# Attention phase: normalising one group ahead, scores directly behind the projections, and an opening that loads in order of use

## The chip, the cores and the metric

The kernel runs on one NeuronCore of one Trainium2 chip. Five engines work side by side and meet only at semaphores: TensorE (PE in the rows; PEld is its weight load), VectorE (DVE), ScalarE (ACT), GpSimd (POOL) and SyncE (SP), which here only issues loads and stores. The metric is the device time of one execution in microseconds (us), lower is better.

## The reference, cut to what matters

Sixty-four images of 3 x 96 x 96 are cut into 36 patches, projected to 256 features, and given a class token, so each image is 37 rows. Two layers follow, each an attention with a residual and a mixture of experts. Layer 0 uses a gated delta-rule attention. Layer 1, whose kernel phase is changed here most, is in short:

```python
x  = layernorm(h)                       # h = output of layer 0, 37 rows an image
q, k, v = x @ Wq + bq, x @ Wk + bk, x @ Wv + bv     # 16 heads of 16
p  = softmax(causal(q @ k.T / 4))
h  = h + (p @ v) @ Wo + bo
xr = layernorm(h)
logits = xr @ w_gate + b_gate           # 8 experts, the best one is taken
out = h + prob[best] * expert[best](xr)
```

## The kernel before, in words

Everything is float32. Three images make a group of 111 rows, and 22 groups cover the 64 images. The program is five phases, one behind the other, each with its own semaphores and an order written out by hand for each engine: the delta-rule attention of layer 0 (`delta_phase`, 0 to about 2350 us), its mixture, the attention of layer 1 (`attention_phase`, about 2770 to 3305 us), its mixture, and the output.

**The opening.** In `delta_phase`, SyncE issues 28 loads one after the other (lines 218 to 236): the first patches `xin`, the patch weights `wlin`, `h1` and `addend`; then twenty small constants that all count into one semaphore, `w_const`; then the big weights, `wqkv` (two loads), `wgate` and `wout`; and last a store of zeros into `lanes_in`, which counts `zeroed`. TensorE, ScalarE and VectorE wait for the whole of `w_const` before they begin, and GpSimd waits for `w_const` and for `zeroed` (lines 284 to 286). The first work is `tokens` (L417), a layer norm on VectorE whose reciprocal square root is one GpSimd instruction (L294), a turn by TensorE (L423, L441's input `xnT`), and then the projections with `wqkv` (L441).

**The attention phase.** `run_steps` (L1545) calls `step(k, p, t)` for k = 0 to 23, twenty of them in a loop of ten turns. p is k modulo 2 and picks one of two buffers of each tile. A step holds the front of group k (merge of `h_in` and `y_in` into `hcur`, layer norm to `xn`, turn, q, k, v, scores, mask, maximum, shift, exponential), the back of group k - 1 (turn of the exponentials `S`, times v, division by the sums `yv`, turn, times `wo`, residual, second layer norm to `xrow`) and the routing of group k - 2 (turn of `xrow`, logits `lg`, the best expert `hot`, ranks by two products of `hot`, row numbers `slot`, and an indirect store on GpSimd). In the old order each engine does this in a step:

- TensorE: turn `S` of k - 1 (L1632, four blocks, each behind its exponential), turn `xn` and `xrow` (L1619), q, k, v (L1650, L1654), probabilities times v (L1664), logits (L1672), scores (L1684), turn `yv`, ranks (L1698, L1699), `wo` (L1704).
- VectorE: merge and layer norm of k (L1769 to L1773), sums of k - 1 (L1780), q and v out of PSUM (L1787, L1791), `yv` (L1796), the expert choice (L1804 to L1128), mask and maximum of the four blocks (L1815, L1818), `prob` and the slots (L1822 to L1864), residual and second layer norm (L1835 to L1846).
- GpSimd: the power for the first norm, `hb` = `hcur` + bias (L1592), four shifts of `S` by the maximum (L1595), the power for the second norm, the indirect store.
- ScalarE: copies of what TensorE turned, k out of PSUM (L1729), exponentials (L1741).

The merge of group k thus stands behind the whole tail of step k - 1 on VectorE, and TensorE's turn of `xn` behind it.

## Time and profile before

| | |
|---|---|
| median of 3 runs | 3598.04 us (3597.0 to 3600.23) |
| the profiled execution | 3596.66 us, its span 3594.9 us |
| PE busy | 3062.1 us (85%) |
| PEld busy | 2838.4 us (79%) |
| DVE busy | 1849.5 us (51%) |
| ACT busy | 1597.9 us (44%) |
| POOL busy | 1410.9 us (39%) |
| mean granted TensorE clock | 0.864 |

The span runs from the first to the last instruction of the execution; 1.8 us lie around it. The shares are averages over five phases with different limits, so they say little of one phase. In the page's 40 slices of 90 us, the first shows PE at 3 tenths (the opening), slices 32 to 37 are the attention phase, and PEclk falls to 6 and 5 tenths there. What a change in a phase is worth has to be read from the timeline of that phase: which engine idles, and who releases it.

### The profile page before, as it was taken

The page shows a single profiled execution, that of the slowest core. Times are in us where ns is not written, and L with a number is a line of the kernel's source. Part 1 is how long each engine was busy: PE and PEld are TensorE (multiplying, and loading weights), DVE is VectorE, ACT ScalarE, POOL GpSimd, SP SyncE. Part 2 cuts the span into 40 slices and gives each one's busy share as a digit, 9 for nine tenths or more (in the row PEclk, how much of TensorE's full clock was granted, in tenths as well). Part 3 has the DMA queues.
Part 4 walks back from the last instruction along what each step waited for, and adds up shares of the span by engine and source line. Part 5 has one row for each costly group of instructions (what it writes and reads, how often), then busy time and mean ns, then how long its engine had stood idle before and what let it go on. Part 6 is the DMA issues. An engine that isn't in the chain of part 4 may idle for free. (4 is left out here: it accounts for less than half of the span.)

```text
span 3594.9 us, 70116 instructions
## 1 busy us (share of the span) xinstructions
PE 3062.1 (85%) x22484; PEld 2838.4 (79%) x22484; DVE 1849.5 (51%) x6759; ACT 1597.9 (44%) x3725; POOL 1410.9 (39%) x2502
## 2 busy tenths in 40 slices
PE   3899998889999889999988899867996888886796
PEld 2789888888888888898888888857995766765685
DVE  3665566656556565655666665522331666665001
ACT  2455555565555556555555655522331222222342
POOL 1555544545544454554445455510110233222011
PEclk8898999998999998989999999878998666665898
DMA  3000000000000000000000000007884000000787
GB/s 140 18 18 21 9 20 20 14 17 18 20 9 20 20 14 17 18 20 9 20 20 14 17 18 16 17 9 285 330 330 164 14 15 14 13 15 10 266 308 242
DMA packets 200074, 231.93 MB, mean 65 GB/s; under 512 B 144990, under 2 KB 174823, under 8 KB 185675
## 3 DMA queue, kind: packets, MB, share of 16 engines
q1 hardware_dynamic: 189483, 218.67, 19.0%
q0 software_dynamic: 10528, 12.47, 1.2%
q8 instruction: 33, 0.54, 0.1%
q14 instruction: 30, 0.25, 0.0%
HBM read 198.19 MB, written 32.82 MB: 64 GB/s over the span
## 5 line engine op out<-in xcount | busy, mean ns | idle before, releaser
L885 DVE SCALAR_TENSOR_TENSOR d_y<-d_bank,d_taps,d_y 128x102 f32<-128x102 f32 (+2 forms) x3696 | 941.7, 319 | 580.4 <-ACT d_y L731 565.9
L441 PE MATMUL d_bank<-d_xnT,d_wqkv 128*128 128x111 f32 x4928 | 665.9, 290 | 21.2 <-ACT d_xnT L724 15.7
L441 PEld LDWEIGHTS d_bank<-d_xnT,d_wqkv 128*128 128x128 f32 x4928 | 638.0, 206 | 37.6 <-ACT d_xnT L724 19.4
L731 ACT ACTIVATE d_y<-d_bank,d_taps 128x111 f32<-128x111 f32 x1232 | 332.6, 359 | 255.1 <-PE d_bank L441 251.2
L788 ACT ACTIVATE d_C<-d_bank 111x512 f32<-111x512 f32 x396 | 231.9, 597 | 327.6 <-PE d_bank L562 154.4
L1354 PE MATMUL m_bank<-m_xT,m_w 128*128 128x128 f32 x2592 | 303.4, 278 | 1.1 <-ACT m_xT L1386 1.1
L1354 PEld LDWEIGHTS m_bank<-m_xT,m_w 128*128 128x128 f32 x2592 | 298.7, 194 | 2.0 <-issue 1.9
L355 POOL TENSOR_TENSOR d_V<-d_KQ 128x148 f32<-128x148 f32 x396 | 165.1, 449 | 335.7 <-ACT d_KQ L745 330.2
L309 POOL TENSOR_TENSOR d_dj<-d_dj,d_g_gt 96x26 f32<-96x26 f32 (+12 forms) x572 | 249.9, 437 | 44.8
L306 POOL TENSOR_TENSOR d_g_gt<-d_dj 96x26 f32<-96x26 f32 (+12 forms) x572 | 235.8, 412 | 45.3 <-DMA d_dj<-lanes_in 2.2
L1364 PE MATMUL m_bank<-m_w,m_hid 128*128 128x256 f32 x864 | 197.5, 382 | 19.2 <-ACT m_hid L1398 15.5
L1325 POOL TENSOR_TENSOR m_carrier<-m_ones 1x1 f32<-1x1 f32 x54 | 9.9, 184 | 502.1 <-DVE m_yo L1468 502.1
L1595 POOL TENSOR_TENSOR a_S<-a_S,a_mx 111x444 f32<-111x444 f32 x88 | 81.7, 928 | 319.1 <-DVE a_mx L1818 319.1
L469 PEld LDWEIGHTS d_bank<-d_ones,d_V 128*111 128x111 f32 x1056 | 155.4, 245 | 56.1 <-POOL d_V L355 56.1
L1364 PEld LDWEIGHTS m_bank<-m_w,m_hid 128*128 128x128 f32 x864 | 159.9, 190 | 43.1 <-ACT m_hid L1398 19.0
L469 PE MATMUL d_bank<-d_ones,d_V 128*111 128x1 f32 x1056 | 155.3, 280 | 45.2 <-POOL d_V L355 45.2
L517 PEld LDWEIGHTS d_bank<-d_KQ 128*111 128x111 f32 x1056 | 159.5, 201 | 11.7 <-issue 10.6
L534 PE MATMUL d_bank<-d_Y,d_N 111*111 111x111 f32 x1056 | 166.3, 331 | 2.0 <-ACT d_di L763 1.9
L517 PE MATMUL d_bank<-d_KQ 128*111 128x148 f32 x1056 | 167.1, 318 | 0.7 <-DVE d_PTC L964 0.7
L534 PEld LDWEIGHTS d_bank<-d_Y,d_N 111*111 111x111 f32 x1056 | 155.0, 241 | 2.5 <-issue 2.0
L776 ACT ACTIVATE d_gs<-d_bank 111x512 f32<-111x512 f32 x44 | 26.2, 597 | 267.7 <-PE d_bank L596 267.7
L745 ACT ACTIVATE d_KQ<-d_y 128x444 f32<-128x444 f32 x176 | 129.9, 758 | 33.4 <-DVE d_y L885 32.9
(242 smaller groups left out, 5665.1 us busy)
## 6 DMA issues: line engine op xcount, KB each, us to landing
m_w<-in_m0w SPq DMA_DIRECT2D x27, 2048.0 KB
m_w<-in_m1w SPq DMA_DIRECT2D x54, 1024.0 KB
m_w<-in_m0w SPq DMA_DIRECT2D x27, 1024.0 KB
d_xin<-in_x SPq DMA_DIRECT2D x22, 333.0 KB, 2.9
d_wqkv<-in_wqkv SPq DMA_DIRECT2D x2, 3584.0 KB
m_xr<-sorted_x SPq DMA_DIRECT2D x54, 128.5 KB, 5.5
d_dj<-lanes_in SPq DMA_DIRECT2D x22, 294.0 KB, 4.9
lanes_out<-d_di SPq DMA_DIRECT2D x22, 294.0 KB, 2.5
```

Of the source, the lines that this page charges most:

```text
L306: ch.link(pool.tensor_tensor(prod, bc(lanes[:, k + 1:BLK, k], 2, k), bc(lanes[:, k, 0:k], 1, rows), ALU.mult))
L309: ch.link(pool.tensor_tensor(lanes[:, k + 1:BLK, 0:k], lanes[:, k + 1:BLK, 0:k], prod, ALU.add))
L355: ins = pool.tensor_tensor(squares[:, m, hh:hh + 4, i:MICRO:NH], k_, k_, ALU.mult)
L441: ins = pe.matmul(conv_bank(k)[:, j * ROWS:(j + 1) * ROWS], wqkv[:, c, blk * 128:(blk + 1) * 128], xnT[:, c, :], start=c == 0, stop=c == D ...
L469: ins = pe.matmul(bank[7][0:MICRO, at:at + 1], squares[:, m, hh, :], ones[:, :], start=True, stop=True)
L517: ins = pe.matmul(bank[4 + q][0:MICRO, j * GRAM:(j + 1) * GRAM], KQ[:, m, h0 + j, 0:MICRO], KQ[:, m, h0 + j, :], start=True, stop=True)
L534: ins = pe.matmul(bank[2 + i % 2][0:MICRO, j * MICRO:(j + 1) * MICRO], N[:, m, HT * b + j, :], Y[:, m, HT * b + j, :], start=True, stop=True)
L731: ins = act.activation(y[:, k % 3, j, :], conv_bank(k)[:, j * ROWS:(j + 1) * ROWS], ACT.Copy, scale=taps[:, 4 * ORDER[k] + j, TAPS - 1:TAPS])
L788: act.activation(to, bank[b + (2 if stage == 2 else 0)][0:MICRO, :].rearrange("p (h c) -> p h c", h=HT), ACT.Copy).then_inc(s[("e_ready", ...
L885: ins = dve.scalar_tensor_tensor(yv, pv, taps[:, 4 * ORDER[k] + j, TAPS - 1 - sh:TAPS - sh], yv, ALU.mult, ALU.add)
L1354: ins = pe.matmul(bank[f % 4][:, part * SLOTS:(part + 1) * SLOTS], w1[:, b, c, col:col + 128], xT[:, b, c, :], start=c == 0, stop=c == DC - 1)
L1364: ins = pe.matmul(bank[4 + b][:, 0:D], hid[:, b, f, :], w2[:, b, f, :], start=f == 0, stop=f == FB - 1)
```

## The change

**Opening.** The loads are issued in another order, `w_const` is split, and the waits move. `ident` counts into `w_tok`; `dtb`, `negA`, `rbias`, `taps` and `wab` count into a new `w_early`; `wqkv` stands right behind these, the other fourteen constants behind `wqkv`, then the store of zeros, `wgate` and `wout`. The waits for `w_const` and `zeroed` go from the start of each engine's program to the first instruction that needs them.

```diff
-        for t, n in ((wab, "wab"), (wrt, "wrt"), (taps, "taps"), (ident, "ident"), (above, "above"),
+        sync.dma_start(ident[:, :], a["ident"]).then_inc(s["w_tok"], 16)
+        for t, n in ((dtb, "dtb"), (negA, "alog"), (rbias, "rbias")):
+            sync.dma_start(t[:, :], a[n].partition_broadcast(ROWS)).then_inc(s["w_early"], 16)
+        for t, n in ((taps, "taps"), (wab, "wab")):
+            sync.dma_start(t[:, :, :], a[n]).then_inc(s["w_early"], 16)
+        for c in range(DC):
+            sync.dma_start(wqkv[:, c, :], a["wqkv"][:, c, :]).then_inc(s["w_qkv"], 16)
+        for t, n in ((wrt, "wrt"), (above, "above"),
                      (s_gt, "s_gt"), (s_le, "s_le"), (up_to, "up_to"), (after, "after"), (causal, "causal"),
                      (spread, "spread"), (countdown, "countdown"), (before, "before"), (sub_step, "sub_step"),
                      (row_number, "row_number"), (rmsw, "rmsw")):
             sync.dma_start(t[tuple(slice(None) for _ in t.shape)], a[n]).then_inc(s["w_const"], 16)
-        for t, n in ((dtb, "dtb"), (negA, "alog"), (rbias, "rbias")):
-            sync.dma_start(t[:, :], a[n].partition_broadcast(ROWS)).then_inc(s["w_const"], 16)
         sync.dma_start(tri[:, :, :].rearrange("p j i -> p (j i)"), a["tri"].partition_broadcast(LANES))\
             .then_inc(s["w_const"], 16)
-        for c in range(DC):
-            sync.dma_start(wqkv[:, c, :], a["wqkv"][:, c, :]).then_inc(s["w_qkv"], 16)
+        sync.wait_ge(s["consts"], OPEN + 5)
+        sync.dma_start(lanes_in, PT[0:LANES].rearrange("p m h t -> p (m h t)")[:, 0:BLK * BLK]).then_inc(s["zeroed"], 16)
         sync.dma_start(wgate[:, :, :], a["wgate"]).then_inc(s["w_gate"], 16)
         sync.dma_start(wout[:, :, :], a["wout"]).then_inc(s["w_out"], 16)
-        sync.wait_ge(s["consts"], OPEN + 5)
-        sync.dma_start(lanes_in, PT[0:LANES].rearrange("p m h t -> p (m h t)")[:, 0:BLK * BLK]).then_inc(s["zeroed"], 16)
...
         pool.dma_start(taken[:, :], a["regions"]).then_inc(s["scattered"], 16)
-        pool.wait_ge(s["w_const"], OPEN + W_CONST)
         pool.wait_ge(s["consts"], OPEN + 5)
-        pool.wait_ge(s["zeroed"], OPEN + 16)
...
+                        if not solve:
+                            pool.wait_ge(s["w_const"], OPEN + W_CONST)
+                            pool.wait_ge(s["zeroed"], OPEN + 16)
                         pool.tensor_tensor(g_gt[:, :, :], bc(g[:, :], 2, T), bc(s_gt[:, :], 1, H), ALU.mult)\
                             .then_inc(s["gt_ready"], 1)
                         pool.tensor_tensor(g_le[:, :, :], bc(g[:, :], 2, T), bc(s_le[:, :], 1, H), ALU.mult)\
...
-        pe.wait_ge(s["w_tok"], OPEN + 48)
-        pe.wait_ge(s["w_const"], OPEN + W_CONST)
+        pe.wait_ge(s["w_tok"], OPEN + 64)
         pe.wait_ge(s["consts"], OPEN + 5)
...
             pe.wait_ge(s["ab_read"], OPEN + n * 2 + 2)
+            if not solve:
+                pe.wait_ge(s["w_const"], OPEN + W_CONST)
```

The order of SyncE's issues, first around `wqkv` before the change (`dtb`, `negA`, `rbias` and `tri` are constants, `lanes_in` the zeros):

```order
L228 DMA d_dtb<-in_dtb 111x8
L228 DMA d_negA<-in_alog 111x8
L228 DMA d_rbias<-in_rbias 111x8
L229 DMA d_tri<-in_tri 96x756
L232 DMA d_wqkv<-in_wqkv 128x7168 x2
L233 DMA d_wgate<-in_wgate 128x2048
L234 DMA d_wout<-in_wout 128x2048
L236 DMA lanes_in<-d_PT 96x784
```

and then the start of the list after it:

```order
L219 DMA d_xin<-in_x 128x666
L220 DMA d_wlin<-in_wlin 128x1536
L221 DMA d_h<-in_pos 111x256
L222 DMA d_addend<-in_rowadd 111x256
L223 DMA d_ident<-in_ident 128x128
L225 DMA d_dtb<-in_dtb 111x8
L225 DMA d_negA<-in_alog 111x8
L225 DMA d_rbias<-in_rbias 111x8
L227 DMA d_taps<-in_taps 128x224
L227 DMA d_wab<-in_wab 128x64
L229 DMA d_wqkv<-in_wqkv 128x7168 x2
L234 DMA d_wrt<-in_wrt 128x16
```

`wqkv` stood behind twenty constants and now stands behind five of them and `ident`.

**Attention phase.** VectorE merges and normalises group k + 1 inside step k, behind v (`first_statistics`, `first_normed`); the second layer norm gets tiles of its own (`hout`, `st2`, `mv2`, `ve2`, `rstd2`). The four mask blocks become two and two, with the expert choice and `yv` between them. TensorE turns `xn` at the start of the step, does the scores straight behind v, then the logits, the product with v, the ranks, and last the turn of `yv` and `wo`. The ranks go into bank 1 beside the logits. `hb` on GpSimd stands at the start of a step. ScalarE's exponentials are also two and two. Steps 20 and 21 come out of the loop, since step 21 has no group to follow.

```diff
         step(0, 0, 0, back=False, route=False)
         step(1, 1, 0, route=False)
-        with eng.Fori(1, GROUPS // 2) as half:
+        with eng.Fori(1, GROUPS // 2 - 1) as half:
             step(2 * half, 0, half)
             step(2 * half + 1, 1, half)
+        step(GROUPS - 2, 0, GROUPS // 2 - 1)
+        step(GROUPS - 1, 1, GROUPS // 2 - 1, follow=False)
         step(GROUPS, 0, GROUPS // 2, front=False)
...
+
+        def step(k, p, t, front=True, back=True, route=True, follow=True):
             g = k
             if front:
-                pool.wait_ge(s["var_ready"], OPEN + g + 1)
-                pool.tensor_tensor(rstd[p][:, :], ve[p][:, :], nhalf[:, :], ALU.pow).then_inc(s["rstd_ready"], 1)
-
+                pool.wait_ge(s["merged"], OPEN + g + 1)
+                if not (isinstance(k, int) and k < 2):
+                    pool.wait_ge(s["h_ready"], OPEN + g - 1)
                 pool.tensor_tensor(hb[p][:, :], hcur[p][:, :], bo[:, :], ALU.add).then_inc(s["hb_ready"], 1)
+            if front and follow:
+                first_norm(k + 1, 1 - p)
+            if front:
                 for c in range(AC):
                     pool.wait_ge(s["max_ready"], OPEN + g * AC + c + 1)
                     pool.tensor_tensor(S[p][:, c], S[p][:, c], bc(mx[p][:, 4 * c:4 * c + 4], 2, ROWS), ALU.subtract)\
...
-        def step(k, p, t, front=True, back=True, route=True):
+        def step(k, p, t, front=True, back=True, route=True, follow=True):
             f, b, r = k, k - 1, k - 2
+            if front:
+                pe.wait_ge(s["xn_ready"], OPEN + f + 1)
+                if back:
+                    pe.wait_ge(s["v_ready"], OPEN + f)
+                turned(bank[0], xn[p]).then_inc(s["xt_full"], 1)
             if back:
                 for c in range(AC):
                     pe.wait_ge(s["exp_done"], OPEN + b * AC + c + 1)
@@ -1633,17 +1660,11 @@
                                            ident[0:ROWS, 0:ROWS])
                     ins.then_inc(s["pt_full"], 1)
             if front:
-                pe.wait_ge(s["xn_ready"], OPEN + f + 1)
-                if back and not (isinstance(k, int) and k < 3):
-                    pe.wait_ge(s["slot_ready"], OPEN + r)
-                turned(bank[0], xn[p]).then_inc(s["xt_full"], 1)
-            if route:
-                pe.wait_ge(s["xrow_ready"], OPEN + r + 1)
-                turned(bank[3], xrow[p]).then_inc(s["x2t_full"], 1)
-            if front:
                 pe.wait_ge(s["xt_ready"], OPEN + f + 1)
                 if route and not (isinstance(k, int) and k < 3):
-                    pe.wait_ge(s["lg_read"], OPEN + r)
+                    pe.wait_ge(s["slot_ready"], OPEN + r)
+                if back and not (isinstance(k, int) and k < 2):
+                    pe.wait_ge(s["yt_ready"], OPEN + b)
...
+            if route:
+                pe.wait_ge(s["xrow_ready"], OPEN + r + 1)
+                turned(bank[3], xrow[p]).then_inc(s["x2t_full"], 1)
+            if front:
+                pe.wait_ge(s["q_ready"], OPEN + f + 1)
+                pe.wait_ge(s["k_ready"], OPEN + f + 1)
+                if back:
+                    pe.wait_ge(s["pt_ready"], OPEN + b * AC + AC)
+                for c in range(AC):
+                    for j in range(4):
+                        ins = pe.matmul(bank[4 + j][0:ROWS, c * ROWS:(c + 1) * ROWS], qT[p][32 * j:32 * j + 32, c, :],
+                                        kT[p][32 * j:32 * j + 32, c, :], start=True, stop=True)
+                        if c == AC - 1:
+                            ins.then_inc(s["s_full"], 1)
+            if route:
+                pe.wait_ge(s["x2t_ready"], OPEN + r + 1)
+                if front:
+                    pe.wait_ge(s["q_ready"], OPEN + f + 1)
+                for c in range(DC):
+                    ins = pe.matmul(bank[1][0:ROWS, 0:E], xrT[p][:, c, :], wg[:, c, :], start=c == 0,
+                                    stop=c == DC - 1)
+                ins.then_inc(s["lg_full"], 1)
...
+                pe.wait_ge(s["hot_ready"], OPEN + r + 1)
+                pe.matmul(bank[1][0:ROWS, E:2 * E], before[:, :], hot[p][:, :], start=True, stop=True)
+                pe.matmul(bank[1][0:ROWS, 2 * E:3 * E], all_ones[:, :], hot[p][:, :], start=True, stop=True)\
+                    .then_inc(s["rank_full"], 1)
...
+            if front:
+                for c in range(2):
+                    act.wait_ge(s["shifted"], OPEN + f * AC + c + 1)
+                    act.activation(S[p][:, c], S[p][:, c], ACT.Exp).then_inc(s["exp_done"], 1)
+            if route:
...
+        def first_statistics(g, q, t):
+            ch = Chain(dve, s["front_chain"], 2, g)
+            dve.wait_ge(s[f"loaded{q}"], OPEN + 32 * t + 32)
+            if not (isinstance(g, int) and g < 2):
+                dve.wait_ge(s["hb_ready"], OPEN + g - 1)
+            dve.tensor_tensor(hcur[q][:, :], h_in[q][:, :], y_in[q][:, :], ALU.add).then_inc(s["merged"], 1)
+            dve.wait_ge(s["merged"], OPEN + g + 1)
+            statistics(ch, st[q], mv[q], ve[q], hcur[q][:, :], s["var_ready"])
+
+        def first_normed(g, q):
+            dve.wait_ge(s["rstd_ready"], OPEN + g + 1)
+            if not (isinstance(g, int) and g < 2):
+                dve.wait_ge(s["xt_full"], OPEN + g - 1)
+            dve.tensor_scalar(xn[q][:, :], hcur[q][:, :], mv[q][:, 0:1], rstd[q][:, :], ALU.subtract, ALU.mult)\
+                .then_inc(s["xn_ready"], 1)
...
+            def masked(cs):
+                for c in cs:
+                    dve.wait_ge(s["s_full"], OPEN + k * AC + c + 1)
+                    dve.tensor_tensor(S[p][:, c], bank[4 + c][0:ROWS, 0:4 * ROWS].rearrange("p (h k) -> p h k", h=4),
+                                      bc(mask[:, :], 1, 4), ALU.add).then_inc(s["masked"], 1)
+                    dve.wait_ge(s["masked"], OPEN + k * AC + c + 1)
+                    dve.tensor_reduce(mx[p][:, 4 * c:4 * c + 4], S[p][:, c], AX.X, ALU.max).then_inc(s["max_ready"], 1)
...
                 dve.tensor_tensor(v[p][:, :], bank[0][0:ROWS, 0:D], bv[:, :], ALU.add).then_inc(s["v_ready"], 1)
+            if front and follow:
+                first_statistics(k + 1, q, t + p)
+                first_normed(k + 1, q)
+            if front:
+                masked(range(0, 2))
+            if route:
+                rt = Chain(dve, s["route_chain"], ROUTE_LINKS, k - 2)
+                dve.wait_ge(s["lg_full"], OPEN + k - 1)
+                dve.tensor_tensor(lg[p][:, :], bank[1][0:ROWS, 0:E], bg[:, :], ALU.add).then_inc(s["lg_read"], 1)
...
+            if front:
+                masked(range(2, AC))
```

TensorE, one whole step before (`a_S` the exponentials, `a_xn` the normalised rows, `a_v,a_PT` the product with v, `a_kT,a_qT` the scores, `a_hot` the ranks, which stand behind the turn of `S`):

```order
L1619 MATMUL a_bank<-a_ident,a_xn 128x111 x2
L1619 MATMUL a_bank<-a_ident,a_xrow 128x111 x2
L1650 MATMUL a_bank<-a_xnT,a_wq 128x111 x8
L1650 MATMUL a_bank<-a_xnT,a_wk 128x111 x8
L1654 MATMUL a_bank<-a_wv,a_xnT 111x256 x2
L1664 MATMUL a_bank<-a_v,a_PT 111x16 x16
L1672 MATMUL a_bank<-a_wg,a_xrT 111x8 x2
L1684 MATMUL a_bank<-a_kT,a_qT 111x111 x16
L1619 MATMUL a_bank<-a_ident,a_yv 128x111 x2
L1698 MATMUL a_bank<-a_hot,a_before 111x8
L1699 MATMUL a_bank<-a_hot,a_all_ones 111x8
L1704 MATMUL a_bank<-a_wo,a_yT 111x256 x2
```

and after, in the first step behind the loop, without the last row, which is `wo`:

```order
L1641 MATMUL a_bank<-a_ident,a_xn 128x111 x2
L1659 MATMUL a_bank<-a_ident,a_S 111x111 x16
L1671 MATMUL a_bank<-a_xnT,a_wq 128x111 x8
L1671 MATMUL a_bank<-a_xnT,a_wk 128x111 x8
L1675 MATMUL a_bank<-a_wv,a_xnT 111x256 x2
L1641 MATMUL a_bank<-a_ident,a_xrow 128x111 x2
L1687 MATMUL a_bank<-a_kT,a_qT 111x111 x16
L1696 MATMUL a_bank<-a_wg,a_xrT 111x8 x2
L1707 MATMUL a_bank<-a_v,a_PT 111x16 x16
L1713 MATMUL a_bank<-a_hot,a_before 111x8
L1714 MATMUL a_bank<-a_hot,a_all_ones 111x8
L1641 MATMUL a_bank<-a_ident,a_yv 128x111 x2
```

The turn of `xn` has moved ahead of that of `S`, the scores from behind the logits to ahead of them, and the ranks ahead of the turn of `yv`.

VectorE before, from the sums of group k - 1 to the routing:

```order
L1780 TENSOR_REDUCE a_sums<-a_S 111x4 x4
L1782 RECIPROCAL a_rinv<-a_sums 111x16
L1787 TENSOR_SCALAR a_qT<-a_bank,a_bq 128x111 x4
L1791 TENSOR_TENSOR a_v<-a_bank,a_bv 111x256
L1796 TENSOR_TENSOR a_yv<-a_bank,a_rinv 111x256
L1804 TENSOR_TENSOR a_lg<-a_bank,a_bg 111x8
L1807 TENSOR_REDUCE a_gx<-a_lg 111x1
```

and after, from q on, where it fills the place between v and the masks (`a_hcur` to `a_xn` belong to group k + 1; rows with ISA or REGISTER_ALU set up a wait):

```order
L1823 TENSOR_SCALAR a_qT<-a_bank,a_bq 128x111 x4
L1827 TENSOR_TENSOR a_v<-a_bank,a_bv 111x256
L1781 ISA
L1784 TENSOR_TENSOR a_hcur<-a_h_in,a_y_in 111x256
L1785 REGISTER_ALU
L1772 BN_STATS a_st<-a_hcur 111x6
L73 ISA
L1774 MEMSET a_ve 111x1
L1775 BN_AGGR a_mv<-a_st 111x2
L73 REGISTER_ALU
L1777 TENSOR_SCALAR a_ve<-a_mv 111x1
L1792 TENSOR_SCALAR a_xn<-a_hcur,a_mv,a_rstd 111x256
```

`yv` no longer follows v; five instructions of the next group's layer norm, with the merge ahead of them, do, and two mask blocks and the expert choice come before `yv`.

## Rows read from the trace of the kernel before

**Rows 1.** Instruction groups, 2750 to 3400 us: busy, mean ns | idle before, releaser.

```profile
L1787 DVE TENSOR_SCALAR a_qT<-a_bank,a_bq 128x111 f32<-128x111 f32 x88 | 23.2, 326 | 58.2 <-PE a_bank L1650 58.2
...
L1791 DVE TENSOR_TENSOR a_v<-a_bank,a_bv 111x256 f32<-111x256 f32 x22 | 9.3, 424 | 38.0 <-PE a_bank L1654 38.0
...
L1796 DVE TENSOR_TENSOR a_yv<-a_bank,a_rinv 111x256 f32<-111x256 f32 x22 | 9.3, 425 | 59.9 <-PE a_bank L1664 59.9
```

**Rows 2.** The line of the merge, L1769: durations, first and last start.

```profile
L1769 DVE TENSOR_TENSOR a_hcur<-a_h_in,a_y_in x22: 415/425/426, 2773.8 to 3266.7; 111x256 f32<-111x256 f32 x22
```

**Rows 3.** Timeline of VectorE, one step: start, duration, what [idle before <-releaser].

```profile
3006.69 2.17 DVE L1780 TENSOR_REDUCE a_sums<-a_S 111x4 f32<-111x444 f32 x4
...
3011.69 1.05 DVE L1787 TENSOR_SCALAR a_qT<-a_bank,a_bq 128x111 f32<-128x111 f32 x4 [2.55 <-PE a_bank L1650]
...
3014.41 0.42 DVE L1791 TENSOR_TENSOR a_v<-a_bank,a_bv 111x256 f32<-111x256 f32 x1 [1.67 <-PE a_bank L1654]
...
3017.45 0.42 DVE L1796 TENSOR_TENSOR a_yv<-a_bank,a_rinv 111x256 f32<-111x256 f32 x1 [2.62 <-PE a_bank L1664]
...
3019.16 0.61 DVE L1815 TENSOR_TENSOR a_S<-a_bank,a_mask 111x444 f32<-111x444 f32 x1
...
3023.88 0.15 DVE L1822 TENSOR_REDUCE a_gx<-a_ex 111x1 f32<-111x8 f32 x1
...
3027.30 0.41 DVE L1846 TENSOR_SCALAR a_xrow<-a_hcur,a_mv,a_rstd 111x256 f32<-111x256 f32 x1 [0.35 <-POOL a_rstd L1600]
...
3027.75 0.43 DVE L1769 TENSOR_TENSOR a_hcur<-a_h_in,a_y_in 111x256 f32<-111x256 f32 x1
...
3029.73 0.82 DVE L1773 TENSOR_SCALAR a_xn<-a_hcur,a_mv,a_rstd 111x256 f32<-111x256 f32 x1 [0.69 <-POOL a_rstd L1590]
```

**Rows 4.** Timeline of TensorE, the same step.

```profile
3007.90 3.75 PE L1650 MATMUL a_bank<-a_xnT,a_wq 128*128 128x111 f32 x16
...
3011.45 2.06 PE L1650 MATMUL a_bank<-a_xnT,a_wk 128*128 128x111 f32 x16
...
3014.21 3.20 PE L1664 MATMUL a_bank<-a_v,a_PT 111*111 111x16 f32 x32
...
3018.85 0.63 PE L1619 MATMUL a_bank<-a_ident,a_yv 111*128 111x111 f32 x2
...
3020.08 2.03 PE L1704 MATMUL a_bank<-a_wo,a_yT 128*111 128x256 f32 x4
...
3022.09 4.62 PE L1632 MATMUL a_bank<-a_ident,a_S 111*111 111x111 f32 x16
```

**Rows 5.** Timelines of ScalarE and GpSimd, the same step.

```profile
3025.00 0.57 ACT L1741 ACTIVATE a_S<-a_S 111x444 f32<-111x444 f32 x1 [0.61 <-POOL a_S L1595]
...
3029.68 0.71 POOL L1592 TENSOR_TENSOR a_hb<-a_hcur,a_bo 111x256 f32<-111x256 f32 x1
```

**Rows 6.** Busy time by stretch (PE, PEld, DVE, ACT, POOL), granted clock, DMA, GB/s.

```profile
3018.70:3019.70 1.00, 1.00 (x11) 0.68 (x5) 0.93 (x4) 0.19 (x2) 0.00 (x0) 0.50 0.00 0
```

**Rows 7.** Timelines of the opening: TensorE, GpSimd, the load queue.

```profile
28.77 4.33 PE L417 MATMUL d_bank<-d_wlin,d_xin 128*111 128x256 f32 x12 [28.77 <-DMA d_tri<-in_tri]
...
54.65 5.94 PE L441 MATMUL d_bank<-d_xnT,d_wqkv 128*128 128x111 f32 x32 [0.54 <-ACT d_xnT L724]
...
63.85 0.76 PE L457 MATMUL d_bank<-d_blog,d_spread 111*111 111x24 f32 x6 [1.09 <-DVE d_sp L895]
...
52.40 0.57 POOL L294 TENSOR_TENSOR d_rstd<-d_ve,d_nhalf 111x1 f32<-111x1 f32 x1 [46.27 <-DMA lanes_in<-d_PT]
...
7.24 0.40 SPq L218 DMA_DIRECT2D d_xin<-in_x  x1
```

**Rows 8.** DMA issues of the opening, 0 to 120 us.

```profile
d_wqkv<-in_wqkv SPq DMA_DIRECT2D x2, 3584.0 KB
...
lanes_in<-d_PT SPq DMA_DIRECT2D x1, 294.0 KB, 24.4
```

**Rows 9.** Busy time by stretch, as rows 6, in the opening.

```profile
30.00:40.00 10.00, 3.10 (x10) 1.99 (x9) 1.18 (x5) 0.00 (x0) 0.00 (x0) 0.76 1.00 421
```

143 lines of the change are left out of this document (51 added, 92 removed).

## The prediction

> **What bounds the kernel now.** I read the page's slices first: two places stand out, the opening, where TensorE works a third of the first 90 us, and the attention phase, where its clock is low. Then the timelines of all engines in both.
>
> In the attention phase the merges of 22 groups start from 2773.8 to 3266.7 us [rows 2], so a step takes 492.9 / 21 = 23.5 us; the steady step of the timeline takes 23.8. The group view shows VectorE idle ahead of q, v and `yv` for 58.2 + 38.0 + 59.9 = 156.1 us [rows 1], each time for TensorE. In the one step that is 2.55 + 1.67 + 2.62 = 6.84 us [rows 3], so VectorE's own chain is 23.8 - 6.8 = 17.0 us. TensorE in its turn has nothing from the end of the last turned block, 3022.09 + 4.62 = 3026.7 [rows 4], until `xn` ends at 3029.73 + 0.82 = 3030.55 [rows 3]: 3.8 us. So neither engine is the bound; they take turns. The loop is `xn`, projections, v times probabilities, `yv`, routing, masks, second norm, merge, `xn`. The clock adds to it: q takes 3.75 us and k, the same sixteen matmuls, 2.06 [rows 4], and after the scores the granted clock is 0.50, which is 1.2 of 2.4 GHz [rows 6].
>
> In the opening, TensorE begins at 28.77 when `tri`, the last constant, lands, and the projections start at 54.65, because the first norm's GpSimd instruction waits until 52.40 for the store of zeros [rows 7]. That store landed 24.4 us after its issue, behind `wqkv` and the rest [rows 8].
>
> **The opening, worked out.** Afterwards GpSimd no longer waits for the zeros, and `wqkv` is the late one. About 1.6 MB (by the shapes in the code) and twice 3584 KB, 7.3 MB [rows 8], stand up to its end: 8.9 MB. At the 421 GB/s that the queue reached when it had large loads [rows 9] this takes 21 us. The first issue is at 7.24 [rows 7], data flow from about 9.5, so `wqkv` is there at 30.5 to 31. The tokens are done long before: their loads are the first 1.3 of the 8.9 MB, there by about 16 (an estimate from the same rate and the pace of issue), tokens 4.3 us [rows 7], norm and turn some 4 more, 24. Projections start at 31.5 instead of 54.65: 23 us less. Bounds: 25 if the early issues pack better, 17 if the fourteen small loads, now issued while `wqkv` flows, share its engines. What has moved behind `wqkv` is needed next by `betas`, 9.2 us after the first projection (63.85 - 54.65) [rows 7], at 40.7. With the others, the fourteen constants were issued and landed between 9 and 28.77 before [rows 7] and have now from 12 to 40.7; if they come late, TensorE and GpSimd stand for the difference, within the bound of 17.
>
> **The attention step, worked out.** Time from the end of `yv`, called Y (before: 3017.87). Take first VectorE behind Y: two masks, half of 3019.16 to 3023.88, 2.36; slots, second norm and `xrow` 3023.88 to 3027.75, 3.87 [rows 3]; sums 2.45 with the reciprocal (3006.69 to 3011.69 less 2.55 idle). It is free for q at Y + 8.7.
>
> TensorE: the ranks and the turn of `yv` took 1.23 together before `wo` (3018.85 to 3020.08) [rows 4]. The ranks may start when `hot` is there, 0.4 before Y, so the turn ends at about Y + 1.1; ScalarE's copy to Y + 1.5; `wo` 2.03, Y + 3.5; the turn of `xn`, which has long been ready, Y + 4.0. The last exponential ends 1.6 us behind the last mask (3025.57 against 3023.9) [rows 3, 5], so at Y + 4.0, and the four blocks of `S` no longer come one by one behind the exponentials. Sixteen matmuls at the low clock are 3.55 by q's pace (3.75 less the last one's overhang) instead of 4.62 [rows 4]: Y + 7.6. Then q. TensorE has by then worked since Y + 1.5 with no gap, where before it had 3.8 us of idleness ahead, so I take the clock as risen here, though it rose only during q before: q 2.06, k and v 2.76 (3011.45 to 3014.21) [rows 4], in PSUM at Y + 12.5. q at 9.7 is later than VectorE's 8.7, but v decides.
>
> From v VectorE goes on alone: v 0.42; merge to `xn` 2.80 before (3027.75 to 3030.55), now 2.39, since the 0.82 of `xn` stood beside GpSimd's `hb` (3029.68 to 3030.39), while the like `xrow` alone took 0.41 [rows 3, 5], and `hb` now comes at the start of the step; two masks 2.36 (logits and scores took 1.44 together, 3017.41 to 3018.85 [rows 4], so the scores are there first); expert choice 1.29 (3017.87 to 3019.16) [rows 3]; `yv` 0.42. TensorE needs a turn, 0.5, these 1.44 and the product with v, 3.20 [rows 4], 5.2 us after v, covered by VectorE's 6.5. One cost is new: the small instructions of the expert choice now stand beside GpSimd's shift of the second block. I add 0.5 us; bounds 0 and 0.9, for the shift took 0.93.
>
> In the rows, `xn` is twice as long beside GpSimd as its like alone [rows 3, 5]. The Trainium skill ("SBUF — State Buffer", section "SBUF: two separate sides") says that VectorE and GpSimd share one pair of ports as an exclusive lock, held for a whole instruction. The trace agrees. By that rule the expert choice could stand until the shift ends, which is the upper of my two bounds and would make the step 0.4 us longer.
>
> Sum: 12.5 + 0.42 + 2.39 + 2.36 + 1.29 + 0.5 + 0.42 = 19.9 us instead of 23.8, 3.9 less. Twenty steps have the full form; the first ones gain part of it and the tail, steps 22 and 23, keeps its order, so I count 20.5: 80 us. What hides the rest: the loads of a group are still issued two steps ahead; `hb`, the power and the indirect store on GpSimd stand behind each other with no one waiting for the store; the second waits for the banks (`slot_ready`, `yt_ready`) are met by Y + 4. What is late next is v. The two steps taken out of the loop cost nothing that I can see (0 to 2 us).
>
> Total: 3596.7 - 23 - 80 = 3493.7 us against the profiled execution's own time (span 3594.9 and 1.8 around it). The median of the runs lies 1.4 above that execution: 3495.
>
> **The rivals.**
> - *Cold q (A).* The turns of `S` do not lift the clock, and it rises, as now, towards the end of q. Then q 3.75, v at Y + 7.6 + 3.75 + 2.76 = 14.1, step 21.5, 2.3 less: 3596.7 - 23 - 47 = 3527. For it: before, `S` was turned and the clock stayed low [rows 4, 6]. Against: those turns came in four pieces behind the exponentials.
> - *VectorE alone bounds (B).* The clock stays high through `wo` and `S`: `wo` half of 2.03, `S` at k's pace 2.06, v at Y + 9.6, when VectorE has just done q. The step is its chain, 17.0 - 0.4 + 0.5 = 17.1; 6.7 less, 137 us: 3437. Against: the product with v and the waits behind it are where the clock fell before.
> - *The opening gives nothing (C).* The constants behind `wqkv` or the weights themselves arrive no earlier than needed before: 3596.7 - 80 = 3517. For it: many small packets, whose landing no row shows under load. Against: `wqkv` is in the middle of the old queue by bytes, and 2 MB of gate and output weights were ahead of the zeros.
> - *Slower (D).* TensorE stays at 1.2 GHz through the whole step, since the busy stretches are cut by waits for q and k. Then q and k 3.75 each and v 2.0 like `wo`: v at Y + 17.1. A turn 0.5, scores and logits twice 1.44, the product with v twice 3.20, `yv` 0.42: 27.3. The step is 3.5 longer, 72 us, less 23: 3646. It decides from a step above 23.8 + 23 / 20.5 = 24.9 us on. Against: TensorE is busier in the new step than in the old one, and the old one had about 7 us at the full clock, from k (3011.45) to 3018.70 [rows 4, 6].
>
> **How the numbers follow.** My forecast 0.55 (its own range 3470 to 3515), A 0.22, B 0.10, C 0.08, D 0.05. The range reaches over A, with the bound of 17 us in the opening, and to B: 3437 to 3550; outside stay D and the far sides of A and B. Two tenths of a per cent is 7 us, about what a measurement can tell from no change. All cases but D are faster; of D's neighbourhood 0.02 falls within 7 us: faster 0.94, same 0.02, slower 0.04.
>
> **What would show it.** Projections with `wqkv` at 31.5, idle until then for a load. Merges 19.9 us apart over 20 steps; VectorE's idleness ahead of `yv` gone, ahead of v 1.3 to 2 us and ahead of q near 1 us; q in 2.1 us; `xn` in 0.41; TensorE's 3.8 us ahead of `xn` gone. A granted clock still 0.50 during q is A; 0.50 throughout is D; a step of 17 with no idleness on VectorE is B. Wrong altogether if VectorE waits for `lg`, `rank_full` or `wo`, which I count as early.

## The result, and the profile after

The changed kernel takes 3486.3 us (median of 4 runs, 3477.69 to 3497.89), the kernel before in the same comparison 3599.14: a ratio of 0.9674, 95% interval 0.9642 to 0.9706. The prediction was 3495 with its own range 3470 to 3515. The profiled execution has a span of 3488.6 us where that of before had 3594.9, 106.3 less. Its busy times, from the page, part 1 (engine, us, share of the span, instructions):

```profile
PE 3002.0 (86%) x22484; PEld 2807.9 (80%) x22484; DVE 1847.4 (53%) x6759; ACT 1599.3 (46%) x3725; POOL 1408.3 (40%) x2502
```

VectorE, ScalarE and GpSimd are busy as long as before within 3 us. TensorE is busy 60 us less, although it does the same matmuls: 80 us less in the attention phase (434.8 from 2770 to 3310 us before, 354.6 from 2770 to 3190 after), and 20 more in the other phases. Of the 80, 35 lie in the turns of `S` (95.2 to 60.4), which no longer come one by one behind the exponentials, and 34 in q (82.2 to 47.8), which ran mostly at 1.2 GHz before. The mean granted clock is 0.883 instead of 0.864.

Where the time went, from the first start of the instruction that begins each stage, in us:

| stage begins | before | after | difference |
|---|---|---|---|
| token projection | 28.8 | 15.7 | -13.1 |
| first projections with `wqkv` | 54.65 | 35.6 | -19.0 |
| first key sums of the delta phase | 89.1 | 75.1 | -14.0 |
| third group's token projection | 197.6 | 189.1 | -8.5 |
| last group's token projection | 2192.6 | 2190.4 | -2.2 |
| first merge of the attention phase | 2773.8 | 2772.9 | -0.9 |
| last `xrow` of the attention phase | 3304.8 | 3186.5 | -118.3 |
| last mixture phase, first rows | 3343.4 | 3225.6 | -117.8 |
| output written | 3578.3 | 3471.5 | -106.8 |

So the attention phase carries the whole gain of this execution, 531.0 to 413.6 us, 117.4 less. Of the opening's 19 us, 0.9 are left 2.7 ms later, and the last mixture phase, which the change does not touch, is 11 us longer (234.9 to 245.9). Neither of the last two was foreseen. They need the experiments.

The line of the merge answers to [rows 2] (durations in ns, first and last start, forms):

```profile
L1784 DVE TENSOR_TENSOR a_hcur<-a_h_in,a_y_in x22: 414/415/426, 2772.9 to 3144.9; 111x256 f32<-111x256 f32 x22
```

(3144.9 - 2772.9) / 21 = 17.7 us a step against 23.5; the steps settle into a repeating 17.6, 19.0, 18.1, mean 18.2. The group view of VectorE, 2700 to 3400 us, answers to [rows 1]:

```profile
L1823 DVE TENSOR_SCALAR a_qT<-a_bank,a_bq 128x111 f32<-128x111 f32 x88 | 22.1, 314 | 11.2 <-PE a_bank L1671 11.2
...
L1792 DVE TENSOR_SCALAR a_xn<-a_hcur,a_mv,a_rstd 111x256 f32<-111x256 f32 x22 | 9.5, 432 | 15.0 <-POOL a_rstd L1602 15.0
...
L1827 DVE TENSOR_TENSOR a_v<-a_bank,a_bv 111x256 f32<-111x256 f32 x22 | 9.3, 425 | 29.8 <-PE a_bank L1675 29.8
...
L1846 DVE TENSOR_TENSOR a_yv<-a_bank,a_rinv 111x256 f32<-111x256 f32 x22 | 9.2, 418 | 3.4 <-PE a_bank L1707 3.4
```

Idle ahead of q, v and `yv`: 11.2 + 29.8 + 3.4 = 44.4 us where it was 156.1. What is left lies mainly ahead of v, 1.35 us a step. The timeline of VectorE from one `yv` to the next gives the two parts of a step that the prediction works with:

```profile
2968.57 0.42 DVE L1846 TENSOR_TENSOR a_yv<-a_bank,a_rinv 111x256 f32<-111x256 f32 x1
...
2980.73 0.43 DVE L1827 TENSOR_TENSOR a_v<-a_bank,a_bv 111x256 f32<-111x256 f32 x1 [1.60 <-PE a_bank L1675]
...
2987.54 0.42 DVE L1846 TENSOR_TENSOR a_yv<-a_bank,a_rinv 111x256 f32<-111x256 f32 x1
```

The first `yv` ends at Y = 2968.99, so Y to v takes 11.74 us, and v to the end of the next `yv`, at 2987.96, takes 7.23. The timeline of TensorE over the same step, to set beside [rows 4]; its last row is from the next step:

```profile
2970.54 2.05 PE L1723 MATMUL a_bank<-a_wo,a_yT 128*111 128x256 f32 x4 [0.45 <-ACT a_yT L1760]
2972.38 0.58 PE L1641 MATMUL a_bank<-a_ident,a_xn 111*128 111x111 f32 x2
2972.76 3.20 PE L1659 MATMUL a_bank<-a_ident,a_S 111*111 111x111 f32 x16
2975.74 2.30 PE L1671 MATMUL a_bank<-a_xnT,a_wq 128*128 128x111 f32 x16
2977.88 1.95 PE L1671 MATMUL a_bank<-a_xnT,a_wk 128*128 128x111 f32 x16
2979.67 1.03 PE L1675 MATMUL a_bank<-a_wv,a_xnT 128*111 128x256 f32 x4
...
2981.05 1.05 PE L1687 MATMUL a_bank<-a_kT,a_qT 32*111 32x111 f32 x32 [0.16 <-issue]
...
2982.44 3.27 PE L1707 MATMUL a_bank<-a_v,a_PT 111*111 111x16 f32 x32
2987.68 0.54 PE L1713 MATMUL a_bank<-a_hot,a_before 111*111 111x8 f32 x2 [1.98 <-DVE a_hot L1138]
...
2991.72 2.59 PE L1659 MATMUL a_bank<-a_ident,a_S 111*111 111x111 f32 x16
```

`xn` is turned straight behind `wo` with nothing to wait for, and the four blocks of `S` in one piece in 3.20 us, where before they took 4.62 and were followed by 3.8 us of idleness. The granted clock (first number behind the five engines; 0.50 is 1.2 GHz, 1.00 is 2.4 GHz) says why q is no longer slow:

```profile
2973.00:2975.00 2.00, 2.00 (x13) 2.00 (x13) 1.54 (x8) 1.40 (x3) 0.75 (x2) 0.50 0.00 0
2975.00:2977.00 2.00, 2.00 (x15) 2.00 (x13) 2.00 (x5) 1.11 (x3) 1.96 (x2) 0.63 0.00 0
2977.00:2979.00 2.00, 2.00 (x21) 2.00 (x19) 1.36 (x6) 0.00 (x0) 0.17 (x1) 1.00 0.22 36
...
2993.00:2995.00 2.00, 2.00 (x19) 2.00 (x18) 1.49 (x5) 1.73 (x4) 1.78 (x3) 0.87 0.00 0
```

In this step the clock rises from 1.2 to 2.4 GHz during q (0.63 in its stretch). In the next one it rises already during the turns of `S` (0.87), which then take 2.59 us, and q 1.95.

The opening answers to [rows 7]:

```profile
35.61 6.37 PE L445 MATMUL d_bank<-d_xnT,d_wqkv 128*128 128x111 f32 x32 [11.57 <-DMA d_wqkv<-in_wqkv]
...
47.73 1.20 PE L463 MATMUL d_bank<-d_blog,d_spread 111*111 111x24 f32 x6 [3.57 <-DMA d_tri<-in_tri]
```

The projections no longer wait for the norm behind the zeros but for the weights, and `betas`, which waited for VectorE before, now waits for a load.

### The profile page after: what moved, and what is told of

It is laid out like the page before. It is cut to its first block and busy times, and to the rows that moved or that the text cites. A ratio compares the mean times of both kernels' runs of the same rounds, so it can differ in the third digit from the quotient of the medians.

```text
span 3488.6 us, 70054 instructions
## 1 busy us (share of the span) xinstructions
PE 3002.0 (86%) x22484; PEld 2807.9 (80%) x22484; DVE 1847.4 (53%) x6759; ACT 1599.3 (46%) x3725; POOL 1408.3 (40%) x2502
## 5 line engine op out<-in xcount | busy, mean ns | idle before, releaser
L475 PEld LDWEIGHTS d_bank<-d_ones,d_V 128*111 128x111 f32 x1056 | 165.0, 259 | 56.6 <-POOL d_V L360 56.6
L475 PE MATMUL d_bank<-d_ones,d_V 128*111 128x1 f32 x1056 | 164.8, 289 | 45.5 <-POOL d_V L360 45.5
L1374 PEld LDWEIGHTS m_bank<-m_w,m_hid 128*128 128x128 f32 x864 | 163.7, 194 | 49.5 <-issue 15.3
L523 PEld LDWEIGHTS d_bank<-d_KQ 128*111 128x111 f32 x1056 | 159.2, 201 | 11.7 <-issue 10.6
L783 ACT ACTIVATE d_gs<-d_bank 111x512 f32<-111x512 f32 x44 | 26.2, 597 | 275.9 <-PE d_bank L602 275.9
L1396 ACT ACTIVATE m_xT<-m_bank 128x256 f32<-128x256 f32 x54 | 20.7, 383 | 272.9 <-PE m_bank L1353 272.8
```

The costliest lines, as they stand in the source:

```text
L475: ins = pe.matmul(bank[7][0:MICRO, at:at + 1], squares[:, m, hh, :], ones[:, :], start=True, stop=True)
L523: ins = pe.matmul(bank[4 + q][0:MICRO, j * GRAM:(j + 1) * GRAM], KQ[:, m, h0 + j, 0:MICRO], KQ[:, m, h0 + j, :], start=True, stop=True)
L1374: ins = pe.matmul(bank[4 + b][:, 0:D], hid[:, b, f, :], w2[:, b, f, :], start=f == 0, stop=f == FB - 1)
```

## The experiments

All kernels were timed against the kernel before on the same chip. An expectation gives its numbers in us.

### The two parts alone, and the changed kernel once more

One kernel has the changed delta phase with the attention phase of before, one the reverse, one is the changed kernel again. The edit of the first, against the kernel before, in short:

```
+        for c in range(DC):
+            sync.dma_start(wqkv[:, c, :], a["wqkv"][:, c, :]).then_inc(s["w_qkv"], 16)
         for t, n in ((wrt, "wrt"), (above, "above"),
...
-        pool.wait_ge(s["zeroed"], OPEN + 16)
...
-        pe.wait_ge(s["w_const"], OPEN + W_CONST)
...
+        pe.wait_ge(s["w_early"], OPEN + W_EARLY)
```

**The opening alone.**

> The opening alone: the delta phase of the changed kernel, the attention phase of the kernel before. Theory 1: the opening's lead (14.0 us at the first key sums, 89.1 against 75.1) is real but mostly given back, since the turns of the delta phase take 103.1, 104.8 or 106.5 us according to where TensorE's clock stands, and a lead shifts that pattern; in the changed kernel 2.2 us were left at the last tokens. Then the median is 3585 to 3599, and the projections start at 35.6 in this run too. Rival: the lead stays whole and was lost in the changed kernel by chance; then about 3585 and the last tokens 14 us earlier than 2192.5. Second rival: the attention phase's saving needs none of it, so that this run and the next add up to the whole change.

Measured: 3590.04 us (3586.26 to 3595.68), ratio 0.9958, interval 0.9944 to 0.9972, that is 10 to 20 us less. Attention phase 532.2 us, as before. The median lies in the expected range, but the reading behind it, that most of the lead is given back, is not borne out: 15 us is the whole lead at the first key sums (14).

**The attention phase alone.**

> The attention phase alone: the delta phase of the kernel before, the attention phase of the changed one. Theory 1: the attention phase saves 117 us (its first merge to its last second norm 531.0 before, 413.6 in the changed kernel) whatever stands ahead of it: 3599 - 117 = 3482, or up to 11 us more if the last mixture again takes 246 us instead of 235. Rival: the clock's phase at the start of the attention phase counts, and the steps of 17.6, 18.1 and 19.0 us come in another mix: 3470 to 3500. If the last mixture is again 10 us longer, its loss comes with the change to the attention phase; if it is 235 us, it was chance.

Measured: 3491.92 us (3488.49 to 3495.28), ratio 0.9695, interval 0.9679 to 0.9711: 110 us less. Attention phase 413.5 us, projections of the opening at 55.1.

**Both, a second time.**

> The changed kernel once more, for the spread. Its four runs were 3477.7 to 3497.9, the four of before 3597.0 to 3600.2 and one of 3614. Theory: the spread sits in the last mixture (246 us in the profiled execution of 3490.4, against 234.9 before) and in the pattern of the delta turns. A profile with a total near 3478 should show the last mixture near 235 us or the last tokens earlier than 2190.3. Rival: the last mixture is always 246 us now, and the spread comes from the attention phase, whose steps would then be other than 17.6, 18.1, 19.0 in turn.

Measured: 3481.56 us (3470.89 to 3485.63), ratio 0.9667, interval 0.9651 to 0.9683: 120 us less. 15 + 110 = 125 and 120 agree within their intervals, so the parts add. The steps of the attention phase are again 17.6, 19.0 and 18.1 us, so the rival is out.

The second profile of the same code tells what belongs to the change and what to one execution. The attention phase took 414.0 us (413.6 the first time). The last mixture phase took 238.9, not 245.9; over all the kernels of this study, none of which changes it, it lies between 234.9 and 245.9. So the 11 us are a spread and not an effect.

The last token projection of the delta phase starts its group at 2190.4 us in the first profile and at 2179.1 in the second, 11.3 us apart. Before it stand 21 turns of the same work. The first takes 75.5 to 86.1 us and the second about 84 or 91. From the third on each takes about 103.1, 104.8 or 106.4 us in every kernel of this study, in an order that differs from one execution to the next; together these nineteen take 1994.5 to 2004.3 us. Of the 11.3 us, 4.5 come from the first two turns and 6.8 from the other nineteen. The granted clock goes with the length of a turn. Three turns that follow each other, in the profile of the changed kernel (stretch, length, busy time of TensorE, its weight load, VectorE, ScalarE and GpSimd, granted clock, DMA share, GB/s):

```profile
402.01:508.48 106.47, 98.05 (x728) 92.58 (x727) 63.38 (x242) 57.69 (x131) 53.66 (x100) 0.89 0.08 16
508.48:613.33 104.85, 95.46 (x728) 90.07 (x727) 63.22 (x242) 57.69 (x131) 53.62 (x100) 0.92 0.08 17
613.33:716.46 103.13, 93.52 (x729) 88.11 (x728) 63.21 (x242) 57.68 (x131) 53.61 (x100) 0.93 0.08 16
```

VectorE, ScalarE and GpSimd are busy as long in all three; TensorE's busy time and the clock differ. It is so in all thirteen profiles: turns of 103.1 us have 0.93, of 104.8 0.92, of 106.4 0.89 or 0.90. The last mixture phase too has 0.97 where it takes 234.9 us and 0.95 where it takes 245.9. No run shows why the clock is granted in one order or another.

That is how -19.0 us at the projections could read as -0.9 at the first merge in one profile and as -13.2 in the next. Over all profiles, the first merge starts at 2773.8 to 2777.8 us in the three with the opening of before and at 2760.6 to 2774.2 in the ten with a changed one, 9 us earlier in the mean. One profile does not tell what an edit in the opening is worth in the end; the timed runs do: 10 to 20 us.

### Weights first

The opening missed its forecast (35.6 us instead of 31.5). The load queue of the changed kernel shows small loads with long issues on both sides of `wqkv` (start, duration of the issue):

```profile
9.76 2.01 SPq L225 DMA_DIRECT2D d_negA<-in_alog  x1
11.81 1.91 SPq L225 DMA_DIRECT2D d_rbias<-in_rbias  x1
13.77 1.52 SPq L227 DMA_DIRECT2D d_taps<-in_taps  x1
...
15.80 0.90 SPq L229 DMA_DIRECT2D d_wqkv<-in_wqkv  x2
...
18.17 14.39 SPq L234 DMA_DIRECT2D d_s_le<-in_s_le  x1
...
43.27 0.43 SPq L235 DMA_DIRECT2D d_tri<-in_tri  x1
```

An issue of 0.4 us becomes one of 14.39 behind the 7.3 MB of `wqkv`. The Trainium skill ("Perfetto Trace Analysis", section "DMA Instruction — HWDGE (DVE, Sync)") says that the window shown for a DMA ends when its descriptors have been generated, and that more of them can be generated than fit into the buffer. The trace agrees that the window is not the transfer: both issues of `wqkv` are over at 16.70, while its packets run from 16.9 to 35.2 us; the window of the small `s_le` behind them lasts until 32.6. What the small loads ahead of `wqkv` cost stands in the stretches of the opening (last column GB/s):

```profile
12.00:16.00 4.00, 0.32 (x1) 0.32 (x2) 0.00 (x0) 0.00 (x0) 0.00 (x0) 1.00 0.22 58
```

From 12 to 16 us the queue carried only small packets and moved 58 GB/s: at the 421 of the sum, (421 - 58) x 4 us = 1.45 MB, or 3.4 us, were lost there. From 28 to 32 us, with the weights flowing, it was 452. The edit, against the changed kernel:

```
         sync.dma_start(ident[:, :], a["ident"]).then_inc(s["w_tok"], 16)
+        for c in range(DC):
+            sync.dma_start(wqkv[:, c, :], a["wqkv"][:, c, :]).then_inc(s["w_qkv"], 16)
...
+        for t, n in ((spread, "spread"), (sub_step, "sub_step")):
+            sync.dma_start(t[tuple(slice(None) for _ in t.shape)], a[n]).then_inc(s["w_beta"], 16)
...
-                pe.wait_ge(s["w_const"], OPEN + W_CONST)
+                pe.wait_ge(s["w_beta"], OPEN + 32)
```

> The changed kernel with another order of loads: wqkv straight behind ident, then the five early constants, then spread and sub_step with a semaphore of their own, which is all that betas waits for; the sign and exponential of negA come behind the first tokens. Theory: in the changed kernel the projections started at 35.6 because the issues of negA, rbias and taps took 1.5 to 2.0 us each and put wqkv's issue to 15.8, and betas waited 3.6 us for tri. Here wqkv is issued at 9.4, and the projections start at 29 to 31; betas does not wait for a load. The first key sums come at 66 to 70 instead of 75.1. The median moves by less than that, 0 to 8 us, since the delta turns fall into their pattern. Rival: the flow itself is the limit (7.3 MB at 0.39 MB a us) and begins no earlier, or the early constants now come too late: projections at 35 or later.

Measured: 3472.84 us (3464.52 to 3478.63), ratio 0.9631, interval 0.9615 to 0.9648; the changed kernel in the same comparison has 3481.56 and 0.9667, 9 us more. The projections did not move, as the rival said:

```profile
12.26 10.56 SPq L229 DMA_DIRECT2D d_negA<-in_alog  x1
22.87 8.84 SPq L229 DMA_DIRECT2D d_rbias<-in_rbias  x1
...
35.45 5.96 PE L447 MATMUL d_bank<-d_xnT,d_wqkv 128*128 128x111 f32 x32 [9.40 <-DMA d_rbias<-in_rbias]
```

The loads that had been ahead of the weights were now stuck behind them, and the projections waited for the last of these; the last packet of the weights ended at 33.9. What did gain is `betas`: it no longer waits for `tri` (3.57 us), and the first key sums are at 70.5 instead of 75.1.

### The repeated vectors on ScalarE's queue

Against the changed kernel; the semaphore of its own for `spread` and `sub_step` is as in the last one:

```
         sync.dma_start(ident[:, :], a["ident"]).then_inc(s["w_tok"], 16)
-        for t, n in ((dtb, "dtb"), (negA, "alog"), (rbias, "rbias")):
-            sync.dma_start(t[:, :], a[n].partition_broadcast(ROWS)).then_inc(s["w_early"], 16)
         for t, n in ((taps, "taps"), (wab, "wab")):
             sync.dma_start(t[:, :, :], a[n]).then_inc(s["w_early"], 16)
...
+        for t, n in ((dtb, "dtb"), (negA, "alog"), (rbias, "rbias")):
+            act.dma_start(t[:, :], a[n].partition_broadcast(ROWS)).then_inc(s["w_early"], 16)
         tokens_turned(0)
```

> The changed kernel with the opening loads in another order again: the two projection weights' loads stand behind the identity, the taps and the gates' small weights, and the three loads that repeat a vector over 111 rows (dt's bias, the decay, the router's bias) are issued by ScalarE on its own queue at the very start. The loads that betas waits for (spread, sub_step) stand straight behind the projection weights, with a semaphore of their own. Before this, with those three behind the projection weights on the one queue, their issues took 10.56 and 8.84 us while the weights flowed, the projections waited for the last of them and started at 35.5 us, although the weights had landed at about 31 to 32. Theory: what held the projections was the small repeated loads, and without them the projections start when the weights land, 31.5 to 32.5 us, 3 to 4 earlier; betas waits for nothing. I expect the first key sums at 67 to 69 us (75.1 in the changed kernel), but of that lead only some 0 to 10 us at the end, as the turns of the delta phase give part of it back: total 3468 to 3483. Rival: the weights themselves land no earlier than 35 us, because the same bytes flow at the same rate whatever order; then the projections stay at 35.5 and the total is that of the run with the weights first, 3473 within 7.

Measured: 3473.15 us (3465.48 to 3483.18), ratio 0.9633, interval 0.9608 to 0.9659, the same as with the weights first. The rival's times held, the projections at about 35 and the total; its reason did not, as the bytes flow sooner now. Timelines of ScalarE's queue, the load queue and TensorE, and two stretches:

```profile
1.32 0.25 ACTq L852 DMA_DIRECT2D d_negA<-in_alog  x1
...
14.22 17.57 SPq L234 DMA_DIRECT2D d_wrt<-in_wrt  x1
...
34.91 5.81 PE L445 MATMUL d_bank<-d_xnT,d_wqkv 128*128 128x111 f32 x32 [9.28 <-DMA d_wqkv<-in_wqkv]
...
12.00:16.00 4.00, 0.00 (x0) 0.00 (x0) 0.00 (x0) 0.00 (x0) 0.00 (x0) 1.00 1.22 363
...
30.00:32.00 2.00, 0.00 (x0) 0.00 (x0) 0.00 (x0) 0.00 (x0) 0.00 (x0) 0.50 0.20 86
```

With an empty queue the same loads are issued in 0.25 us (`negA`) and 0.37 (`rbias`), and the stretch from 12 to 16 us is full (363 GB/s). By 32 us 8.8 MB have moved (the six stretches of 4 us from 8 us on, summed), and the full flow is over at about 30 us, 4 us earlier than in the changed kernel. So the hole was real and is gone. What replaced it is a thin tail of the weights themselves. The trace has `wqkv` as 256 packets of 28,672 bytes. In the full flow sixteen of them start in every microsecond. From 30.5 us on only three run at a time, 1.06 us each, one behind the other: they start at 30.66, 30.70 and 31.00, then at 31.72, 31.77 and 32.06, then at 32.78, 32.83 and 33.12, and the last ends at 34.19, 0.7 us before the projections start. In the changed kernel the last fourteen packets end together, between 34.7 and 35.2. Why three streams fall behind is open. The opening's gain over the changed kernel is at `betas`, not at the projections: the first key sums are at 71.2.

### The scores put back

The edit on TensorE, against the changed kernel:

```
                 ins.then_inc(s["v_full"], 1)
...
-            if front:
-                pe.wait_ge(s["q_ready"], OPEN + f + 1)
...
                 pe.wait_ge(s["v_ready"], OPEN + b + 1)
...
+            if front:
+                pe.wait_ge(s["q_ready"], OPEN + f + 1)
...
             if route:

                 pe.wait_ge(s["hot_ready"], OPEN + r + 1)
```

> The changed kernel with one thing put back on TensorE: the sixteen score matmuls stand behind the logits and the product with v, ahead of the ranks, where they stood before, instead of straight behind the projections. Nothing else differs. My theory is that a step of the changed kernel is a loop of v, VectorE's own work from v to yv (7.23 us), and TensorE's work from yv to the next v (10.8 to 11.7 us), and that putting the scores ahead of the product with v takes them out of the second part. If so, they come back here behind yv's predecessor: TensorE reaches them only after the product with v (2982.4 + 3.3 = 2985.7 us in a step where v is copied at 2980.7), and they end about 1 us later, at v + 6.0, still ahead of yv at v + 7.2, so TensorE's path does not lengthen by itself; what is late is the exponentials on ScalarE, which start 5 us later behind the two first masks, and with them the turned blocks of S, the projections and v. The last exponential then sets the step: the last score at v + 6.0, the two last masks behind yv as now, so I expect 1 to 3.5 us more a step than the changed kernel's 18.2, between 19.2 and 21.7, and 20 to 70 us in all: 3505 to 3550. The rival is that the place of the scores is free, because the masks of the second half stand behind yv in either order: then the step stays 18.2 and the time at 3485, and the whole gain belongs to the norm within the step.

Measured: 3575.72 us (3571.01 to 3579.39), ratio 0.9919, interval 0.9902 to 0.9935. That is 14 us less than the opening alone took (0.9958). The attention phase takes 523.1 us, since its first steps are shorter, and the steady step 23.9 us, no better than before. One place tells it, the masks (group view of VectorE, 2800 to 3100 us, then TensorE and VectorE in one step):

```profile
L1807 DVE TENSOR_TENSOR a_S<-a_bank,a_mask 111x444 f32<-111x444 f32 x51 | 31.2, 611 | 58.1 <-PE a_bank L1706 58.1
...
2971.95 0.42 DVE L1827 TENSOR_TENSOR a_v<-a_bank,a_bv 111x256 f32<-111x256 f32 x1 [1.60 <-PE a_bank L1675]
...
2972.96 4.64 PE L1696 MATMUL a_bank<-a_v,a_PT 111*111 111x16 f32 x32
...
2977.53 1.85 PE L1706 MATMUL a_bank<-a_kT,a_qT 32*111 32x111 f32 x32
2979.40 0.62 DVE L1807 TENSOR_TENSOR a_S<-a_bank,a_mask 111x444 f32<-111x444 f32 x1 [4.73 <-PE a_bank L1706]
```

The direction of the expectation held, its size did not (19.2 to 21.7 expected). It let the scores end at v + 6.0 and took `yv` to be unmoved. But the clock now falls in the middle of the product with v (granted 0.65 from 2974 to 2976 us and 0.50 behind), which takes 4.64 us instead of 3.27, and the scores 1.85 instead of 1.05: they end at v + 7.4. And two masks and the expert choice stand ahead of `yv` on VectorE, so all of them, `yv` too, wait: `yv` starts at v + 11.6 instead of v + 6.8.

### The scores alone

The kernel before, with its scores behind the projections and nothing else changed:

```
                 ins.then_inc(s["v_full"], 1)
+            if front:
+                pe.wait_ge(s["q_ready"], OPEN + f + 1)
+                pe.wait_ge(s["k_ready"], OPEN + f + 1)
...
             if back:
                 pe.wait_ge(s["v_ready"], OPEN + b + 1)
```

> The kernel before with one thing moved on TensorE: the sixteen score matmuls straight behind the projections, ahead of the logits and the product with v; the norm of the next group still stands across the loop's end as before, and the opening is that of before. Together with the changed kernel, with the one that has the norm within the step and the scores late (step 23.9 us, VectorE idle 58.1 us ahead of the masks in 12 steps, so 4.8 us a step, for the scores) and the kernel before (23.8), this fills a table of two by two. My theory is that neither edit alone shortens the step, since each leaves one idle place that has the other's length: with the scores early and the norm late, VectorE has the masks of the next group at once but in the old order it does the merge and xn first and yv has to wait for the product with v that now comes about 1 us later behind the scores. I expect a step between 23.3 and 25.0 and a total of 3585 to 3630. The rival is that the scores alone carry the gain: then the step is 18 to 20 and the total 3500 to 3525.

Measured: 3654.81 us (3650.72 to 3661.76), ratio 1.0138, interval 1.0119 to 1.0158: 50 us slower, outside the expected 3585 to 3630. The step is 26.1 to 26.3 us. The group view of VectorE and the step on TensorE:

```profile
L1794 DVE TENSOR_TENSOR a_yv<-a_bank,a_rinv 111x256 f32<-111x256 f32 x12 | 5.1, 425 | 53.5 <-PE a_bank L1675 53.5
...
3008.78 1.05 PE L1663 MATMUL a_bank<-a_kT,a_qT 32*111 32x111 f32 x32 [0.36 <-issue]
3009.76 3.94 PE L1675 MATMUL a_bank<-a_v,a_PT 111*111 111x16 f32 x32
```

VectorE idles 53.5 / 12 = 4.5 us ahead of `yv`, where it was 2.6 [rows 3]: the product starts 1.3 us behind VectorE's copy of v (3008.46), where it started 0.2 us ahead of it before [rows 3, 4], and, since the clock falls before it has ended (granted 0.60 from 3012 to 3013), takes 3.94 instead of 3.20. These two are 2.2 of the 2.3 us that a step is longer; the expectation had the later product and not the clock. In the old order nobody can use the early scores, as the masks stand behind `yv`. So the four cases, in us of the attention phase and of a steady step:

| | norm across the step's end, the rest as before | norm within the step, the rest as changed |
|---|---|---|
| scores late | 531.0, 23.9 | 523.1, 23.9 |
| scores early | 578.5, 26.2 | 413.6, 18.2 |

The changed order without the early scores gives next to nothing, the early scores alone cost 2.3 us a step, both together give 5.7. The changed order opens a place on VectorE (two masks ahead of `yv`), and only the early scores can fill it. The columns differ by more than the norm: the masks two and two with the expert choice between them, the place of the ranks and the turn of `xn` at the start of the step go with it. No run takes these apart, so how much of the 5.7 us hangs on the norm itself is not shown.

### `yv` ahead of the expert choice, and the statistics ahead of v

Two edits that take different things off VectorE's path from v to `yv`, and both together. The first moves `yv` on VectorE, its turn and `wo` on TensorE and its copy on ScalarE ahead of what each of them does for the expert choice. On VectorE, against the changed kernel:

```
                 masked(range(0, 2))
-            if route:
-                rt = Chain(dve, s["route_chain"], ROUTE_LINKS, k - 2)
...
             if back:
                 dve.wait_ge(s["y_full"], OPEN + k)
...
+            if route:
+                rt = Chain(dve, s["route_chain"], ROUTE_LINKS, k - 2)
```

> The changed kernel with yv ahead of the expert choice: on VectorE yv stands behind the first two masks and ahead of the five instructions of the choice; on TensorE the turn of yv and wo stand ahead of the ranks; on ScalarE the copy of the turned yv stands ahead of the exponential of the logits. The same instructions otherwise. Theory: the loop goes v, VectorE to yv, TensorE to v. The choice (lg, maximum, and the rest, 1.29 us, and 0.5 for the instruction that stood beside GpSimd's shift) leaves the first part, but yv then has to wait for TensorE's product with v, which ends 2985.7 - 2980.73 = 5.0 us behind v, where now yv starts at v + 6.8. So yv moves by 1.3 to 1.8 us earlier, and the path from yv to v stays at 10.8 to 11.7 us unless q waits for VectorE, which now does the choice behind yv (its idle time ahead of q is 0.6 us and ahead of v 1.6 us, so it has about that much to give). A step is then 16.8 to 17.5 instead of 18.2, 15 to 30 us in all: 3455 to 3470. Rival 1: VectorE's chain is the bound by now (it is idle for 2.3 us of a step), and the choice only moves from one place to another: step 17.9 or more, gain under 8 us. Rival 2: the later ranks hold up GpSimd's slots and the indirect store, and the mixture phase starts later, slower by some us.

Measured: 3478.57 us (3469.23 to 3483.37), ratio 0.9645, interval 0.9628 to 0.9662; the changed kernel, timed twice, has 0.9674 and 0.9667, so no gain that can be told. The steps are 18.3, 17.4, 18.9, mean 18.2. The first rival held: the path from v to `yv` is shorter, but the choice now stands ahead of the last two masks, and with them the exponentials, the turns of `S` and q come later by as much. The attention phase is even 7 us longer (420.9 against 413.6 and 414.0): from the last merge to the last `xrow` it takes 47.5 us instead of 41.6. The timed runs do not tell these 7 us from the spread.

The second:

```
+            if front and follow:
+                first_statistics(k + 1, q, t + p)
             if front:
                 dve.wait_ge(s["v_full"], OPEN + g + 1)
                 dve.tensor_tensor(v[p][:, :], bank[0][0:ROWS, 0:D], bv[:, :], ALU.add).then_inc(s["v_ready"], 1)
             if front and follow:
-                first_statistics(k + 1, q, t + p)
                 first_normed(k + 1, q)
```

> The changed kernel with the statistics of the next group's first norm (four small VectorE instructions, the merge first) between q and v instead of behind v; xn stays behind v. Theory: VectorE stands idle 1.35 us a step ahead of v (29.8 us in 22 steps), and then does the merge and the statistics, about 1.3 us, on the way to yv. Put into that idle time they leave the chain from v to yv, and xn loses its wait for rstd (0.69 us). I expect 1.0 to 1.3 us less a step, 20 to 27 us in all: 3457 to 3465. Rival: the path from v to yv is bound on TensorE (scores 1.05, logits 0.56, product with v 3.27 and the wait for hot), not on VectorE, and nothing is gained; the time is 3480 to 3490.

Measured: 3454.66 us (3450.41 to 3460.82), ratio 0.9593, interval 0.9577 to 0.9609. The attention phase takes 389.7 us, the step 17.1, 1.1 less than in the changed kernel. The group view of VectorE, 2800 to 3100 us:

```profile
L1807 DVE TENSOR_TENSOR a_S<-a_bank,a_mask 111x444 f32<-111x444 f32 x70 | 42.8, 612 | 9.8 <-PE a_bank L1687 9.8
...
L1830 DVE TENSOR_TENSOR a_v<-a_bank,a_bv 111x256 f32<-111x256 f32 x18 | 7.6, 424 | 5.8 <-PE a_bank L1675 5.8
...
L1792 DVE TENSOR_SCALAR a_xn<-a_hcur,a_mv,a_rstd 111x256 f32<-111x256 f32 x18 | 7.4, 409 | 0.4 <-POOL a_rstd L1602 0.3
```

Of the 1.35 us ahead of v 0.3 are left (5.8 / 18), the wait of `xn` for `rstd` is gone, and what is new is 0.5 us ahead of the masks, for the scores. TensorE is busy in 16.5 of the 18 us from 2966 to 2984, VectorE in 15.8. The run with both edits fits TensorE as the bound now: work taken off VectorE's path gains nothing there.

> The changed kernel with both edits: yv ahead of the expert choice and the statistics of the next first norm between q and v. Theory: VectorE then reaches yv after v, xn and two masks, 0.4 + 0.4 + 2.4 = 3.2 us behind v, ahead of TensorE's product with v, which ends 5.0 us behind v. So TensorE alone is the bound of that part, and the two gains do not add in full: step 10.8 to 11.7 + 5.5 = 16.3 to 17.2, 22 to 40 us less than the changed kernel, 3445 to 3462. If VectorE's whole chain were the bound (18.2 less 2.3 idle = 15.9 us) the step could not fall under 15.9. Rival: each of the two edits gives the same thing, and both together give no more than the better of them.

Measured: 3459.72 us (3454.35 to 3464.69), ratio 0.9596, interval 0.9580 to 0.9612: the same as the statistics alone (0.9593), with a step of 17.1 us again. The rival held. The row shows where the first edit goes (the same view):

```profile
L1838 DVE TENSOR_TENSOR a_yv<-a_bank,a_rinv 111x256 f32<-111x256 f32 x18 | 7.6, 425 | 22.1 <-PE a_bank L1707 22.1
```

VectorE reaches `yv` early and waits 1.2 us a step for the product with v. The attention phase takes 396.8 us, 7 more than with the statistics alone, as with the first edit by itself.

### The opening and the statistics together

> The opening of the kernel with ScalarE's three loads together with the statistics of the next first norm between q and v. The two stand in different phases, so their gains should add: the statistics gave a step of 17.05 instead of 18.2 us and 24 us less in the attention phase (389.7 against 414.0), the opening gave 10 us with the weights first. I expect 3440 to 3455. The rival is that the lead of the opening is given back in the turns of the delta phase, whose length depends on the state in which each starts (103.1, 104.8 or 106.4 us): then it is no faster than the 3454.7 of the statistics alone.

The edit is the one of the repeated vectors and the one of the statistics. Measured: 3450.14 us (3446.28 to 3452.15), ratio 0.9565, interval 0.9549 to 0.9581, within the expected 3440 to 3455. The attention phase takes 389.2 us, the first key sums are at 70.7. This is the fastest kernel of the study, about 36 us below the changed one (3486.3) by medians of different comparisons. Over the statistics alone (0.9593, interval 0.9577 to 0.9609) the intervals touch, so the share of the opening in it isn't settled.

## Why the prediction was right, and where it was not

The total came within 9 us, but as the sum of two terms that were off in opposite directions: the opening forecast at -23 gave -15 (10 to 20), and the attention phase at -80 gave -117 in the profile and -110 in the runs. That the total came so close is in part luck. The mechanism of the attention phase held; its size was too small by about a third.

**The opening.** That it would be `wqkv` for which the projections wait, held: 11.57 us of idleness, for that load, ahead of them. The time did not: 35.6 and not 31.5 (19.0 us less, within the bounds of 17 and 25). The step that failed is the one that lets 8.9 MB flow at 421 GB/s in 21 us: the 8.9 MB were right (the stretches of the profile from 8 us to the start of the projections add up to about that), the rate over the whole was 8.9 MB in 26.1 us, 341 GB/s. The small loads put ahead of the weights held the queue from 9.8 to 15.3 us. The profile before had a warning of this: from 16 to 24 us, with only constants queued, it shows 66 and 67 GB/s. The bound of 17 named the fourteen loads behind `wqkv`; the ones ahead of it entered the sum by their bytes alone, within the 1.6 MB. And `betas`, counted as covered at 40.7, was not: the constants behind `wqkv` stood behind the issue of 14.39 us, `tri` is issued at 43.27 and `betas` stands 3.57 us for it, at 47.73. 19.0 less at the projections became 14.0 at the key sums, below the bound of 17.

What no step had was the delta phase's turns: a lead of some 14 us enters a phase whose own length moves by about 10 us between executions, with the granted clock.

**Y to v, 12.5 us: too long.** Measured 11.7 and 10.8 in two steps that follow each other. (The terms of the prediction add up to 12.4 and not 12.5.) Turning `S` was put at 3.55, the low clock throughout, and took 3.20 at that clock and 2.59 where the clock rose within it; it starts at Y + 3.8, not 4.0. q, put at 2.06, took 2.30 and 1.95. The choice between my forecast and the rival of a cold q was the right one, but I fixed the point at which the clock rises (between `S` and q), and that point moves.

**v to `yv`, 7.38 us: 7.23.** The sum of rows held term by term. So did the 0.5 us for the expert choice beside GpSimd's shift (1.81 us from the start of `lg` to that of `yv`, for the 1.29 of before), and the timelines of VectorE and GpSimd show which instruction pays it:

```profile
2985.92 0.16 DVE L1839 TENSOR_REDUCE a_gx<-a_lg 111x1 f32<-111x8 f32 x1
2986.12 0.73 DVE L1841 TENSOR_SCALAR a_lm<-a_lg,a_gx 111x8 f32<-111x8 f32 x1
...
2985.89 0.93 POOL L1616 TENSOR_TENSOR a_S<-a_S,a_mx 111x444 f32<-111x444 f32 x1 [0.25 <-DVE a_mx L1810]
```

`a_lm` starts within the shift, takes 0.73 and ends with it, at 2986.85 and 2986.82. The reduction just ahead of it lies beside the shift too and takes its usual 0.16. In the group view the mean of `a_lm` is 0.73 in the changed kernel. With the first edit (`yv` ahead of the choice) it starts at 2980.81, later within the shift, takes 0.37 and ends at 2981.18, the shift at 2981.16. In the kernel with both edits, where the choice stands behind `yv`, it is 0.23:

```profile
L1850 DVE TENSOR_SCALAR a_lm<-a_lg,a_gx 111x8 f32<-111x8 f32 x17 | 3.9, 231 | 0.6
```

The Trainium skill ("SBUF — State Buffer", section "SBUF: two separate sides") restricts the lock to VectorE operations in a two-port mode or with two SBUF inputs. The trace agrees in that one of two neighbours was held, to the end of GpSimd's instruction, and the other was not; the mode in which the held one ran is not in the trace. The prediction quoted the rule without that restriction and let all of the choice be exposed, 0.9 us at most; the 0.5 that was taken is what one instruction costs.

**The step, 19.9 us: 18.2.** 11.0 (18.2 - 7.2) and 7.2 instead of 12.5 and 7.4. 1.7 us less in each of 20.5 steps is 35 of the 37 us between -80 and -117.

**The rivals.** Cold q did not come: q takes 2.30 and 1.95, not 3.75. VectorE alone as the bound (17.1) did not come either; VectorE still idles 1.35 us a step ahead of v and 0.5 ahead of q. One more edit (the statistics) reached 17.1, with TensorE the busier of the two. That the opening gives nothing is excluded by the run with the opening alone (0.9958, interval below 1). The low clock throughout is excluded by k at 1.95 and the stretches at 1.00.

**What would show it.** The idle time ahead of `yv` is gone (3.4 us in 22 steps), ahead of v it is 1.35 (1.3 to 2 said), ahead of q 0.5 (near 1 said), and only 0.2 in the steps from 2800 to 3100 us. `xn` takes 0.41, and the 3.8 us of TensorE ahead of it are gone; instead TensorE idles 1.6 to 2.0 us ahead of the ranks, for `hot`. The numbers of the list that missed are the projections at 31.5, the merges 19.9 apart and, by half or more, the idleness ahead of q.

**The two edits as one.** The prediction costed the norm and the scores in one chain and never asked what either is worth by itself. The table of two by two shows that its 80 us hung on the early scores and the rest of the new order together.

## What to carry to other kernels

When two engines take turns, look for the work of one that can fill the other's wait, and check that what this work needs is there too: the new order without the early scores left the step as it was, the early scores alone cost 1.4%, both gave 3%. Place small loads that nobody needs yet neither ahead of a large one nor in front of something urgent behind it, and give each consumer a semaphore for its own loads. Judge a small lead at the start of a long program by timed runs, not by one profile.

## What the runs showed of the hardware

- Small loads were issued in 0.25 to 0.56 us each on an empty queue; behind 7.3 MB one or two of them took 8.84 to 17.57 us each, and the last of these issues ended 2.2 to 2.6 us before the last packet of the 7.3 MB.
- From 12 to 16 us, with only small packets queued, 58 GB/s flowed; 363 when the weights had been queued by then.
- One load of 7.3 MB ended in two ways: with all its last packets within half a microsecond, or with three packets at a time over the last 3.5 us, at 64 to 86 GB/s. What decides it was not tested.
- Turns of the same instructions take 103.1, 104.8 or 106.4 us, with a granted clock of 0.93, 0.92 and 0.89 to 0.90, in an order that changes from one execution to the next; the untouched last mixture phase takes 234.9 to 245.9 us. What sets the order was not tested.
- The 32 matmuls of the product with v took 3.20 us in the kernel before [rows 4] and 3.27 in the changed one; placed so that the clock fell within them, 3.94 and 4.64. What an instruction costs depended on where in the step it stood.
- A `tensor_scalar` of 111x8 took 0.73 us or 0.37 beside a GpSimd instruction, according to where within it it started, and ended with it; away from it 0.23; a reduction of the same size just ahead of it, beside the same GpSimd instruction, kept its 0.16.
